# Causal mask of the score maxima: added by VectorE inside its maximum pass instead of by TensorE matmuls

**Profiler page.** One profiled execution on the slowest core, in us unless ns is written; L12 is line 12 of the kernel. 1 busy time (PEld: TensorE's weight loads), 2 busy tenths in 40 slices (PEclk: granted clock), 3 DMA queues, 4 the chain that ended last, 5 costly groups with the idle time before them and its releaser, 6 DMA issues.

```text
span 1744.4 us, 24965 instructions
## 1 busy us (share of the span) xinstructions
PE 1606.6 (92%) x9026; PEld 943.8 (54%) x9026; DVE 1110.0 (64%) x1824; ACT 784.4 (45%) x1611; POOL 872.4 (50%) x725
## 2 busy tenths in 40 slices
PE   5899999995999999999999999999999999889877
PEld 4787777774544444444445444444444444433665
DVE  7556666642886676777676676777667667710566
ACT  4322222321015555565556555655555556567211
POOL 0000000003016677677676767767667767777541
PEclk9999999998559999999999999999999999999988
DMA  5455566446920045035115304503503500131898
GB/s 181 136 179 168 187 194 193 145 164 167 221 76 26 20 86 135 20 74 132 39 34 121 90 20 91 135 20 79 135 20 85 133 22 19 53 107 31 258 331 290
DMA packets 109977, 201.38 MB, mean 115 GB/s; under 512 B 14368, under 2 KB 32288, under 8 KB 108832
## 3 DMA queue, kind: packets, MB, share of 16 engines
q1 hardware_dynamic: 98768, 177.79, 37.1%
q10 hardware_dynamic: 11088, 22.02, 3.8%
HBM read 123.22 MB, written 76.28 MB: 114 GB/s over the span
## 4 chain that ended last, share of the span: by engine, by line
PE 73%; DVE 13%; DMA 4%; issue 4%; POOL 2%; ACT 2%; SPq 1%; ACTq 0%; POOLq 0%; DVEq 0%
PE psS L1250 16%; PE psO L1273 15%; PE psM L1222 12%; PE psP L1162 10%; DVE mx L1015 6%; PE psL L1279 5%; PE psP L1175 5%; PE psP L1186 3%; DMA gr<-gate 3%; PE psT L1117 2%; PE psL L1288 2%; PE psM L1225 2%; DVE mneg L1032 2%; POOL acc L715 2%; ACT Pb L834 1%
## 5 line engine op out<-in xcount | busy, mean ns | idle before, releaser
L1015 DVE TENSOR_REDUCE mx<-psM 128x1 f32<-128x512 f32 (+3 forms) x1061 | 658.4, 676 | 328.2 <-PE psM L1222 186.5
L834 ACT ACTIVATE Pb<-psS 128x512 f32<-128x512 f32 (+3 forms) x1101 | 514.3, 528 | 394.9 <-PE psS L1250 372.0
L715 POOL TENSOR_TENSOR acc<-acc,Pb 128x1024 f32<-128x1024 f32 (+2 forms) x308 | 597.4, 1968 | 142.9 <-PE psO L1273 101.5
L1250 PE MATMUL psS<-Qs,Ks 97*128 97x512 f32 (+1 forms) x1223 | 489.4, 420 | 12.0 <-ACT Pb L834 7.7
L1222 PE MATMUL psM<-Ks,Qs 96*128 96x512 f32 (+3 forms) x1218 | 440.4, 396 | 54.3 <-DVE mx L1015 32.6
L1250 PEld LDWEIGHTS psS<-Qs,Ks 97*128 97x128 f32 x1223 | 233.0, 195 | 269.7 <-issue 125.2
L1222 PEld LDWEIGHTS psM<-Ks,Qs 96*128 96x128 f32 x1218 | 236.3, 199 | 107.9 <-DVE mx L1015 60.2
L1273 PE MATMUL psO<-Pb,Vs 128*32 128x512 f32 (+3 forms) x2304 | 275.4, 549 | 6.1 <-POOL Pb L698 6.1
L698 POOL TENSOR_SCALAR_AFFINE_SELECT Pb<-Pb 128x256 f32<-128x256 f32 x240 | 94.9, 406 | 165.9 <-ACT Pb L834 163.7
L661 POOL TENSOR_TENSOR rstd<-ve,mhalf 128x4 f32<-128x4 f32 x16 | 16.1, 1009 | 321.6 <-DVE ve L923 321.6
L1279 PE MATMUL psL<-Pb,ones 128*32 128x512 f32 (+3 forms) x1072 | 130.5, 556 | 0.0
(11 more groups left out here) (111 smaller groups left out, 1726.7 us busy)
## 6 DMA issues: line engine op xcount, KB each, us to landing
Qs<-q_hi SPq DMA_DIRECT2D x32, 512.0 KB, 13.0
Ks<-k_hi SPq DMA_DIRECT2D x32, 512.0 KB, 10.9
xt<-in_L_attn_x SPq DMA_DIRECT2D x8, 1024.0 KB, 6.1
q_hi<-st_hi SPq DMA_DIRECT2D x32, 256.0 KB, 3.2
q_lo<-st_lo SPq DMA_DIRECT2D x32, 256.0 KB, 3.3
k_hi<-st_hi SPq DMA_DIRECT2D x32, 256.0 KB, 4.0
k_lo<-st_lo SPq DMA_DIRECT2D x32, 256.0 KB, 4.3
v_quad<-vs SPq DMA_DIRECT2D x32, 256.0 KB, 3.3
```

What stands on the lines that cost most here:

```text
L715: g.tensor_tensor(to[:, :, o:], to[:, :, o:], Pb[s % RING][:, heads, o:], ALU.add).then_inc(sum_done, 1)
L834: a.activation(weights(s, h)[:, o:], score_bank(s * HQ + h, last)[:, o:], ACT.Exp, scale=SCALE).then_inc(exp_done, 1)
L1015: v.tensor_reduce(flat[:, heads, slots], all_banks[max_bank(n)][:, 0:ns * w].rearrange("p (a b c) -> p a b c", a=nh, c=w), AX.X, ALU.max). ...
L1250: t.matmul(score_bank(n, last)[:, o:], Ks[par][0:MROW + 1, h, j * P:(j + 1) * P], Qs[par][0:MROW + 1, h, c * CW + o:(c + 1) * CW], start=T ...
```

**Old kernel.**

| what | value |
|---|---|
| time, median of 3 runs | 1746.27 us (1740.81 to 1749.38) |
| profiled execution: time, span | 1746.13 us, 1744.4 us |
| busy over the span: PE, DVE, ACT, POOL | 1606.6, 1110.0, 784.4, 872.4 us |
| busy in 800 to 1000 us: PE, DVE, ACT, POOL | 193.41, 138.36, 115.56, 146.72 us |
| mask matmuls (L1225) into psM | 339, 89.1 us busy, mean 263 ns |
| of them 128 columns wide | 246, 58.6 us busy, mean 238 ns |
| VectorE's reduction of a 384-column bank (L1015) | mean 557 ns |
| VectorE's idle time before L1015 | 328.2 us, 186.5 of it ended by PE L1222 |
| PE's waits for VectorE's maxima (L1222 for L1015) | 32.6 us, 15 times |
| PE timeline without a mask: maxima matmuls (L1222) start at | 979.00, 979.47, 979.95 us |
| VectorE's scan of 512 columns (L995) | mean 1261 ns |

**Reference program.**

```python
xn = _layernorm(x, axis=-1)
scores = jnp.einsum('bthd,bshd->bhts', q, k)
mask = jnp.tril(jnp.ones((T, T), dtype=scores.dtype))
scores = scores * mask
attn = jax.nn.softmax(scores / T ** 0.5, axis=-1)
out = jnp.einsum('bhts,bshd->bthd', attn, v).reshape(B, T, H * Dh)   # then @ Wo
g = _silu(_L0_ffn_ref(xn, ...))      # ternary weights
x = x + s * g
```

**Change tried.** TensorE no longer adds the mask to a bank by a matmul of an identity and a block of large negative numbers. For a bank that reaches the diagonal VectorE runs one `tensor_tensor_reduce` per segment: it adds the mask (bf16, in SBUF, now 512 columns wide, zero but for its last block) to the segment, writes the sum back to PSUM, and leaves the row maximum in `mx`. Such a bank thus takes 1, 2 or 4 VectorE passes: per quad 64 passes for 44 banks. The other 96 banks keep their `tensor_reduce`. The constants on GpSimd follow, without the bf16 identity.

```diff
+def diagonal(seg):
+    h, tile, k0, w = seg
+    return k0 + w == (tile + 1) * P
...
-        identb = sbuf(pc, "identb", [P, P], BF16)
-        negm = sbuf(pc, "negm", [P, CT, P], BF16)
+        negm = sbuf(pc, "negm", [P, CW], BF16)
...
-                        v.tensor_reduce(flat[:, heads, slots],
-                                        all_banks[max_bank(n)][:, 0:ns * w].rearrange("p (a b c) -> p a b c", a=nh, c=w),
-                                        AX.X, ALU.max).then_inc(mx_done, 1)
+                        bank = all_banks[max_bank(n)]
+                        if diagonal(segs[0]):
+
+                            for z, (h, tile, k0, _) in enumerate(segs):
+                                part = bank[:, z * w:(z + 1) * w]
+                                slot = tile * CT + k0 // CW
+                                ins = v.tensor_tensor_reduce(out=part, in0=part, in1=negm[:, CW - w:], scale=1.0, scalar=-3e38,
+                                                             op0=ALU.add, op1=ALU.max, accum_out=flat[:, h, slot:slot + 1])
+                        else:
+                            ins = v.tensor_reduce(flat[:, heads, slots], bank[:, 0:ns * w].rearrange("p (a b c) -> p a b c", a=nh, c=w),
+                                                  AX.X, ALU.max)
+                        ins.then_inc(mx_done, 1)
...
                     for z, (h, tile, k0, w) in enumerate(segs):
-                        last = z == len(segs) - 1
-                        diag = k0 + w == (tile + 1) * P
                         ins = t.matmul(bank[:, z * w:(z + 1) * w], Q[0:STACK, h, tile * P:(tile + 1) * P],
-                                       K[0:STACK, h, k0:k0 + w], start=(z == 0), stop=last and not diag, skip_group_check=True)
-                    if diag:
-                        ins = t.matmul(bank[:, 0:len(segs) * w].rearrange("p (a b) -> p a b", b=w)[:, :, w - P:], identb[:],
-                                       negm[:, 0:len(segs), :], start=False, stop=True, skip_group_check=True)
+                                       K[0:STACK, h, k0:k0 + w], start=(z == 0), stop=(z == len(segs) - 1), skip_group_check=True)
                     ins.then_inc(M_full, 1)
```

More of the change, by code:

```diff
@@ L343, in build @@
         const_c = sem("const_c")
-        FOR_MAXIMA, FOR_SCORES = 7, 9
+        FOR_MAXIMA, FOR_SCORES = 6, 8
         kq_low = [sem(f"kq_low{i}") for i in range(2)]
@@ L667, in _ @@
             pool.wait_ge(const_c, 1)
-            g.tensor_copy(identb[:], ident[:]).then_inc(const_c, 1)
+            g.memset(negm[:], 0.0).then_inc(const_c, 1)
             pool.wait_ge(const_c, 2)
-            g.memset(negm[:], 0.0).then_inc(const_c, 1)
+            g.affine_select(out=negm[:], in_=negm[:], compare_op=ALU.is_ge, fill=-BIG, base=CW - P,
+                            pattern=[[-1, CW]], channel_multiplier=1).then_inc(const_c, 1)
             pool.wait_ge(const_c, 3)
-            g.affine_select(out=negm[:], in_=negm[:], compare_op=ALU.is_ge, fill=-BIG, base=0,
-                            pattern=[[0, CT], [-1, P]], channel_multiplier=1).then_inc(const_c, 1)
+            g.memset(zrow[:], 0.0).then_inc(const_c, 1)
             pool.wait_ge(const_c, 4)
-            g.memset(zrow[:], 0.0).then_inc(const_c, 1)
-            pool.wait_ge(const_c, 5)
             g.affine_select(out=zrow[:], in_=zrow[:], compare_op=ALU.is_gt, fill=-BIG, base=P - 1,
                             pattern=[[0, HQ], [0, NT]], channel_multiplier=-1).then_inc(const_c, 1)
-            pool.wait_ge(const_c, 6)
+            pool.wait_ge(const_c, 5)
             g.memset(zrow[:, :, 0:NT - 1], 0.0).then_inc(const_c, 1)
@@ L683, in _ @@
             g.memset(Ks[0][MROW:MROW + 1, :, :].bitcast(F32), 1.0).then_inc(const_c, 1)
-            pool.wait_ge(const_c, 8)
+            pool.wait_ge(const_c, 7)
             g.memset(Ks[1][MROW:MROW + 1, :, :].bitcast(F32), 1.0).then_inc(const_c, 1)
```

**Forecast.** TensorE was taken to bound the attention loop, VectorE the first maxima before it. Removed masks -50 us, VectorE's added work +12 in the loop and +7 before it: -31 us, 1715 us, 8 times in 10 between 1692 and 1765 us.

**After the run.** Run time stayed within half a per cent, down by 0.36%.

The kernel after the change takes 1738.24 us (median of 10 runs) against 1747.13 us before. The ratio of the time after to the time before is 0.9964, its 95% interval 0.9947 to 0.998. By that ratio it is faster by a third of a per cent, some 6 us (the two medians are 9 us apart); 31 us were forecast.

What follows compares the result with a forecast made beforehand.

Steps and rivals of the forecast that it cites:

- 19 us for VectorE's longer work: VectorE's added passes: 12 us charged in the loop at the row maxima, 7 us exposed before the loop.
- TensorE sets the pace in the loop: Attention loop, about 540 to 1600 us: TensorE 96% busy is the limit; VectorE, 69% busy, mostly waits for matmuls.
- The masks hold TensorE for 50 us: Loop masks hold TensorE 0.14, 0.19 or 0.30 us by width: 7.2 us per quad, 50 us over seven quads.
- The new pass costs 0.1 us more for its accumulator: VectorE's two-operand pass from PSUM: accumulator assumed to add 0.1 us a pass, 6 us per quad.
- The split of the narrow banks adds 3 us per quad, mostly hidden: VectorE, 44 reductions per quad become 64 passes: 3 us more per quad, mostly hidden in the loop.
- The strongest way to end slower, a new pass that waits for GpSimd: New VectorE pass waits for GpSimd's port; VectorE becomes the limit, about 1790 us; slower by any way 0.16.

**Why the prediction was wrong.**

The forecast was 1715 us, from 50 us saved by TensorE less 19 us for VectorE's longer work; 1738.24 us were measured. That lies inside the forecast's range of 1692 to 1765 us, but the change was worth 6 us by the ratio and 9 us by the medians, not 31. The step that failed is the saving: that 50 us taken from TensorE in the attention loop come off the kernel's time. The main cause: most of TensorE's gain was turned into a longer wait. At the row maxima, twice per quad, VectorE's passes over 32 elements wait for GpSimd's running adds, and TensorE, three banks ahead, stops until they are through. When they get through is set by GpSimd, so a TensorE that comes earlier waits longer: 4.2 us between matmuls after the change and 2.7 before it, at the second row maxima of each quad, and 47.6 us of waits for the maxima in all in place of 32.6. Of the 3.8 us that TensorE gained per quad away from the row maxima it gave back 3.0 us there. With these passes replaced by reductions that don't wait, the change takes the kernel from 1711.9 to 1691.7 us, 20 us; with them in place it is worth 6 to 9 us. One waiting pass put back at each row maxima brings 1691.7 to 1732.0 us.

Below, a step is the time from the first value matmul of one block of keys and queries to that of the next; a quad has 40 of them, and the row maxima fall into steps 6 to 9 and 17 to 19.

- **TensorE sets the pace in the loop.** Right between the row maxima: the steps there fell by nearly what their masks had held, 2.09 us for the stretch of steps 10 to 16 with its 18 masks of 0.13 us. Wrong at the row maxima, where VectorE and behind it GpSimd set it. The average busy share, 96%, hid two short stretches of each quad. The profile before showed them as TensorE's waits for the maxima, 32.6 us, 15 times. They are small beside 1745 us; what counts is that they absorb most of what is saved ahead of them.
- **The masks hold TensorE for 50 us.** This is the term that failed. The pitch of a 128-column mask was read as 0.14 us; the median over four quads is 0.13 us (0.599 us from maxima matmul to maxima matmul with it, 0.469 without). A 256-column mask was put at 0.19 us and a 512-column one at 0.30 us by estimate; the traces have 0.125 us for the 256-column mask (0.480 against 0.355 us), no more than for the narrow one, and 0.18 us for the 512-column one (0.582 against 0.400 us). 44 x 0.127 us x 7 quads are 39 us, and 41 us with the wide masks at 0.18. (The loop holds 323 of the 352 masks and not 308, as the last quad has 15 too; that is 2 us more.) So some 10 of the 50 us were never there. Of the rest the chip gave 15 us when the mask matmuls were left out and nothing put in their place, and 22.6 us when the waiting passes were gone from both kernels as well. That some 16 us are still missing then has in part a known place: in steps 6 to 9, where four masks are gone, a quad takes 1 us longer and not 0.5 us less, some 10 us over seven quads, and the value matmuls now wait there 0.9 us per quad for GpSimd's mask of the exponentials. The other 6 us were not followed up.
- **The new pass costs 0.1 us more for its accumulator.** No run shows that cost. The read of the accumulator takes 0.14 us and the next pass starts beside it, so the pitch at 512 columns is 0.605 us against the reduction's 0.598. The 0.1 us made up 6 of the 9 us of VectorE work per quad in the forecast. The Trainium skill, "VectorE: DVE Perf Modes", "Two Vector instructions with no wait between them", has an operation that writes out its accumulator as two instructions. The trace agrees, with 512 passes and 512 reads.
- **The split of the narrow banks adds 3 us per quad, mostly hidden.** Right: 3 us and a bit by the pitches, and steps away from the row maxima did not change by more than 0.03 us when VectorE's new passes were added to the kernel before and the mask matmuls kept. The 19 us charged for VectorE (12 in the loop, 7 before it) were 10 us by that run, 1757.4 us, of which 2 us lie before the loop. The other 8 lie at the row maxima, where the forecast had looked for them; with the waiting passes gone, VectorE's new passes cost 2.4 us, within the spread of the runs.
- **The strongest way to end slower, a new pass that waits for GpSimd.** The mechanism was right and put on the wrong pass. The new pass reads one operand from PSUM, and its starts stay 0.25 us apart at 128 columns in a stretch where GpSimd adds without a break (990.35 to 995.06 us). The passes that do wait stood in the kernel before: 1357, 1765 and 923 ns in the mean for 32 elements, and 0.18 us where GpSimd is idle. The forecast named VectorE's pass over two SBUF operands as one that seems to wait, but did not look for one at the row maxima. The Trainium skill, "SBUF — State Buffer", "Who interferes with whom", says that VectorE's pass over two SBUF inputs contends with a GpSimd instruction that reads SBUF, that `tensor_scalar` can in its two-port modes, and that `tensor_reduce` on this chip never does. The runs agree: 2823 ns in the mean for the pass over two SBUF operands, 0.32 to 0.34 us for the reductions at the same place.
- **Clock.** Not in the prediction. Through the first maxima the granted clock stands at 0.50, 1.2 GHz, but for 3 to 7 us in some runs, until 528.4 us before and 540.1 us after, and the first output of the loop comes 4.3 us later after the change. It stands at 0.50 until 540.0 us too in the kernel after with the row maxima by two reductions. But it rises at 528.0 us in that same kernel with one waiting pass put ahead of the reductions, and there the first output comes 3.3 us earlier (532.2 us for 535.5). So the late rise is not tied to the change itself, and it goes with some 3 of the 4.3 us; what brings it on is open. In the 4 us stops the clock falls again for 3 to 7 us, and for 3.4 us behind most of the 2.7 us stops before the change, which is part of what they cost; that part was not measured by itself.

Also open is which break in GpSimd's work lets a waiting pass through: before, the pass over two SBUF operands ended (1002.67 us) at the border of two of GpSimd's adds (1002.62), and after, the same pass saw the ends of two adds go by (1005.08 and 1007.38 us) before it ended at 1008.14.

**What to carry to other kernels.**

Before a saving on the busiest engine is summed up, look along one period for points where it is stopped by something that keeps its own time. What is saved ahead of such a point can be lost there, and the point is found by comparing the start of each step before and after, not by shares of busy time. Tiny VectorE passes whose mean is many times their smallest duration, beside long GpSimd passes, are such a point: bring them into a form that doesn't wait, such as a reduction of one SBUF operand. And take the cost of a matmul or a VectorE pass from the distance of starts with and without it, one measured distance per width, not from one width scaled.

**What the runs showed of the hardware.**

- A matmul of a bf16 identity over 128 or over 256 columns, between two fp32 matmuls, holds TensorE for 0.125 to 0.13 us either way, and one over 512 columns for 0.18 us; the record of the 128-column one says 0.23 us.
- A VectorE pass over 128x32 elements with two SBUF operands took 0.18 us with GpSimd idle and up to 4.75 us beside its adds, through the ends of more than one of them, and ended within 0.06 us after an instruction of GpSimd ended; sixteen such passes cost the kernel 40 us.
- `tensor_tensor_reduce` on PSUM with a bf16 operand in SBUF runs at the pace of `tensor_reduce` (0.605 against 0.598 us for 512 columns), its accumulator's read hidden.
